# Feature sums of a block in three parts of nine matmuls instead of one run of 27

## The diff under test

The sums of block b-1 are cut by chunks: chunks 0 to 2 of all three stretches after the first pair of block b (and its share of the first product), chunks 3 to 5 after the second pair, and chunks 6 to 8 after the third. The waits for the loads, for `ehot` and for the bank stand ahead of the first part; `e_used` is signalled after the last. The accumulation in the PSUM bank stays open over the windows in between, which write other banks. The sums of the last block, behind the loop, stay in one piece.

```diff
-            def sums(b):
-                for q in range(EPB):
-                    j = b * EPB + q
-                    pe.wait_ge(e_in[j % ERING], 16 * (j // ERING + 1))
-                pe.wait_ge(ehot_ready, b + 1)
-                wait(pe, e_out, b - 1)
-                for i in range(EJ):
+            def sums(b, i0=0, i1=EJ):
+                if i0 == 0:
+                    for q in range(EPB):
+                        j = b * EPB + q
+                        pe.wait_ge(e_in[j % ERING], 16 * (j // ERING + 1))
+                    pe.wait_ge(ehot_ready, b + 1)
+                    wait(pe, e_out, b - 1)
+                for i in range(i0, i1):
                     for q in range(EPB):
                         last = nc.tensor.matmul(psE[b % 2][q * SW:(q + 1) * SW, 0:EA], ehot[b % 2][:, q, i, :],
                                                 ebuf[:, (b * EPB + q) % ERING, i, :], start=i == 0, stop=i == EJ - 1)
-                last.then_inc(e_used, 1)
+                if i1 == EJ:
+                    last.then_inc(e_used, 1)
...
-                    if n == SLOT and b >= 1:
-                        sums(b - 1)
+                    if n <= SLOT and b >= 1:
+                        sums(b - 1, n * EJ // (SLOT + 1), (n + 1) * EJ // (SLOT + 1))
```

## What the kernel has to compute

```python
h = relu(layernorm(x))
for k in range(3):                       # layer 1
    msg = concat([h[dst], h[src], edge_attr, cond]) @ U_W[k].T + U_b[k]
    agg = segment_sum(msg, dst, N)
    h = gru_cell(agg, h, Wih[k], Whh[k], bih[k], bhh[k])
x = x + h
h = relu(layernorm(x))                   # layer 2
w = norm * exp(-(relu(lam) + 1e-4) * dt)
x = x + segment_sum(h[src] * w[:, None], dst, N)
```

## The kernel as it stood

| what | value |
| --- | --- |
| median of 3 runs | 980.45 us (977.88 to 985.66) |
| profiled execution | 979.6 us, span 977.5 us |
| TensorE busy, whole span | 847.4 us (87%) |
| TensorE / VectorE / ScalarE busy, 200 to 250 us | 47.68 / 44.85 / 30.43 us of 50 |
| DMA share, 200 to 250 us | 0.97, 286 GB/s |
| VectorE tile for the sums (`ehot`) | 35 times, 1050 ns median |

### One profiled run, no edit

The page is one execution under the profiler, slowest core; times in us unless marked ns, Lnnn a source line. Parts: engine busy times, 40 slices in busy tenths (PEclk is TensorE's granted clock), DMA queues, the critical chain, the costliest instruction groups (busy, mean ns, idle before and its releaser), DMA issues.

```text
span 977.5 us, 19833 instructions
## 1 busy us (share of the span) xinstructions
PE 847.4 (87%) x8468; PEld 576.7 (59%) x8469; DVE 449.0 (46%) x737; ACT 313.5 (32%) x684; POOL 24.6 (3%) x45
## 2 busy tenths in 40 slices
PE   0165899999699999899689999968999995999997
PEld 0065899999699899745344454534454453444453
DVE  3788899999599899015520111251011127000010
ACT  1464566656365566233310111140011112400000
POOL 4500000000000000000000000000000000000000
PEclk9987999999799999979899999979999997899999
DMA  5445699999789999890014334502435047088761
GB/s 148 129 89 138 204 306 290 294 294 305 225 244 304 300 281 299 274 371 1 1 55 182 119 140 171 185 0 78 159 119 184 0 156 316 2 318 336 289 259 42
DMA packets 162490, 185.84 MB, mean 190 GB/s; under 512 B 128767, under 2 KB 137911, under 8 KB 153301
## 3 DMA queue, kind: packets, MB, share of 16 engines
q1 hardware_dynamic: 155662, 160.46, 50.4%
q10 hardware_dynamic: 5588, 20.96, 5.5%
q0 software_dynamic: 1136, 2.99, 1.1%
HBM read 121.10 MB, written 63.30 MB: 189 GB/s over the span
## 4 chain that ended last, share of the span: by engine, by line
PE 81%; DVE 8%; ACT 4%; issue 2%; SPq 2%; DMA 2%; DVEq 0%; ACTq 0%
PE psum L1387 21%; PE psum L1470 14%; PE psum L1293 10%; PE psum L1249 7%; PE psum L1265 4%; PE psum L1250 4%; PE psum L1251 3%; PE psum L1410 3%; PE psum L1411 3%; PE psum L1400 2%; PE psum L1401 2%; PE psum L1414 2%; PE psum L1402 2%; PE psum L1413 2%; SPq L426 1%
## 5 line engine op out<-in xcount | busy, mean ns | idle before, releaser
L1387 PE MATMUL psum<-area,hp 128*128 128x450 f16 x1050 | 209.6, 360 | 5.3 <-DVE hp L1170 5.3
L1249 PE MATMUL psum<-area 128*128 128x150 bf16 x1050 | 169.8, 237 | 27.6 <-DVE area L968 22.3
L1387 PEld LDWEIGHTS psum<-area,hp 128*128 128x128 bf16 x1050 | 102.2, 98 | 113.0 <-issue 12.0
L1250 PE MATMUL psum<-area 128*128 128x75 bf16 x1050 | 163.7, 203 | 0.9 <-issue 0.9
L1251 PE MATMUL psum<-area 128*128 128x75 bf16 x1050 | 163.0, 200 | 0.0
L1470 PE MATMUL psum<-area,firstAgg 128*128 128x450 f32 x350 | 135.3, 547 | 6.2 <-ACT firstAgg L658 6.2
L968 DVE TENSOR_TENSOR area<-area 128x2280 bf16<-128x2280 bf16 x105 | 140.4, 1338 | 0.0
L700 ACT ACTIVATE area<-psum 128x450 f16<-128x450 f32 x175 | 96.1, 549 | 131.9 <-PE psum L1251 131.9
L1293 PE MATMUL psum<-area,hp 128*128 128x180 f16 (+1 forms) x1350 | 125.8, 240 | 2.8 <-issue 1.6
L1249 PEld LDWEIGHTS psum<-area 128*128 128x128 bf16 x1050 | 103.6, 99 | 33.0 <-DVE area L968 15.4
L1470 PEld LDWEIGHTS psum<-area,firstAgg 128*128 128x128 f32 x350 | 66.6, 191 | 73.8 <-issue 71.6
(11 more groups left out here) (178 smaller groups left out, 735.4 us busy)
## 6 DMA issues: line engine op xcount, KB each, us to landing
w_dram<-area SPq DMA_DIRECT2D x35, 1125.0 KB, 7.7
area<-c_dram SPq DMA_DIRECT2D x14, 2812.5 KB, 9.7
area<-w_dram SPq DMA_DIRECT2D x7, 5625.0 KB, 16.6
x_all<-in_edge_attr SPq DMA_DIRECT2D x105, 288.0 KB, 4.4
c_dram<-area ACTq DMA_DIRECT2D x35, 562.5 KB, 6.9
out<-x_all SPq DMA_DIRECT2D x6, 256.0 KB
rec_dram<-area SPq DMA_DIRECT2D x1, 1171.9 KB
x_all<-in_x SPq DMA_DIRECT2D x1, 832.0 KB
```

Of the source, the lines that this page charges most:

```text
L1249: nc.tensor.matmul(ps, lo, K[:, 0:2, :], start=True, stop=False)
L1250: nc.tensor.matmul(ps[:, 1, :], lo, K[:, 2, :], start=False, stop=False)
L1387: last = nc.tensor.matmul(psP[J % 2][:, 0:HALF], hp[q][:, s, :], strmC[n % 3][:, :, s, :], start=s == 0 and q == 0, stop=s == HI - 1 and q ...
```

## A guess before measuring

The prediction took TensorE to set the building stage's pace, VectorE close behind. Waiting for the third stretch's load was to add 0.8 us a block, 26 us over some 33 blocks, giving 1006 us, range 984 to 1034 us.

## Timing with the edit

Change in run time: +1.5%.

The kernel with the change took 995.92 us (median of 4 runs, 990.75 to 1001.96) against 979.16 us for the one before (977.50 to 985.66): ratio 1.0153, 95% interval 1.0103 to 1.0203, 16.8 us slower. The profiled execution after is the slowest of the four, 1001.96 us, so its trace shows some 6 us more than the median: the last matmul of the sums starts 16.6 us later in it than in the trace before (418.7 against 402.1 us), and what is left of the difference lies behind the building stage, where the granted clock from 420 to 600 us was 0.91 against 0.95.

A forecast was written before the change was run, and what follows sets the result against it.

The forecast's parts named there:

- TensorE paces the stage and the change moves no work off it: Building stage, 200 to 250 us: TensorE busy 47.68 us of 50, VectorE 44.85; the change removes no work.
- The first part would wait for the third load: First part of a block's sums: data there 5.6 to 7.2 us after the previous sums end, TensorE's work near 5.0 us.
- 5.0 us of work stand between the sums and the next: After the change, TensorE has three pairs with products, near 5.0 us, before the next sums; 8.69 us pass there today.
- the need comes 2.4 us earlier: First part of the sums needs the third stretch about 2.4 us earlier: one pair with product, one pair of windows.
- The load is issued 2.4 to 2.8 us after the sums end: SyncE's queue: sums end at 205.59 and 215.45 us, loads are issued at 208.35 and 217.82 us.
- the load wait of 0.8 us a block: New loop of 9.3 to 10.9 us against about 9.0 us; lower half taken, 26 us over some 33 blocks.
- The needed load, the first of three, lands in the lower half of 3.2 to 6.0 us: Loads of edge features land 3.2 to 6.0 us after issue, median 4.4; lower half taken for the first of three.
- A block takes about 9.0 us now: Building stage of the kernel before: about 9.0 us a block, set against a new loop of 9.3 to 10.9 us.
- Each added change of form costs 0.1 us, hidden if TensorE waits: Two added changes between forms of matmul in each block: 0.1 us each allowed, hidden if TensorE waits anyway.
- The time would be 1006 us, in 984 to 1034 us: Whole kernel: 1006 us; chances: faster by over 1% 0.07, within 1% 0.23, slower by over 1% 0.70.

The follow-up runs named there:

- single extra matmuls: Kernel before plus unread 65-column matmuls, bf16 and f32 with 128 or 32 weight columns, between windows of each block's third pair from block 4: 1000.54 us against 975.96 us.

## Review

### Why the change made the kernel slower, and where the prediction held

**The main cause is the early need for the load of a block's third stretch of edge features.** Its buffer slot is free only when the sums before are done, and the first part of the next sums needs it two pairs of windows earlier than the one place did. The early wait alone shows it. With the 27 matmuls left in one place and nothing but the waits ahead of them moved to after the first pair, the kernel took 992.66 us against 975.96 us, 16.7 us slower, as much as the change itself (995.92 against 979.16 us, 16.8 us). With only the wait for this third load put back, it took 978.61 us against 979.61 us: no loss at all. With the waits one pair later it took 982.01 us against 979.61 us, no clear difference.

**The second cause is the extra runs of 32-column matmuls.** Three parts inside the third pair, with almost no earlier need, took 983.53 us against 975.96 us, 7.6 us slower; five parts took 990.85 us, 14.9 us slower. On TensorE each extra run costs 0.23 us: two of them lengthened the most frequent distance of two blocks from 8.56 to 9.02 us. The two causes do not add up, 16.7 and 7.6 us alone but 16.8 us together. Taking the early need away (the parts in one pair) leaves 7.6 us of the loss; taking the runs away (the waits early, one place) leaves all of it. So the early need is the larger of the two.

**Inside the change's own trace the wait for the load is the smaller term.** From the end of one block's sums to the first part of the next, the median block there has 1.1 us to the issue and 3.5 us to the landing, 4.6 us, against 5.0 us of TensorE's work: the load is there in time. TensorE waited for it in five blocks, 3.6 us together. In all, its stage grew by 17.5 us (346.4 against 328.9 us between the end of the first sums and the last): 13.9 us are its own work, chiefly the extra runs, and 3.7 us are stalls. What the early need does beyond the 3.6 us is seen beside the kernel with three parts in one pair: there TensorE's short stops behind a packet of the instruction queue fell from 8.0 to 2.6 us and paid back much of the runs' price; with the change they came to 11.9 us. With the early waits alone they came to 13.1 us, beside 7.9 us of waiting at the load. Why an early wait brings these stops is open, and a kernel with the change and one more slot in the ring was not run.

Point by point:

- *TensorE paces the stage and the change moves no work off it.* Right, but the change adds work: its time without stalls went from 302.8 to 316.7 us from the end of the first sums to the last.
- *The first part would wait for the third load; 5.0 us of work stand between the sums and the next.* Right on the work, 212.14 to 217.16 us in the trace after, 5.02 us; but TensorE waited there in five blocks and not in each. (That the need comes 2.4 us earlier was added up too low: one pair with its product and one pair are 2.6 us by the same rows. The forecast did not use it.)
- *The load is issued 2.4 to 2.8 us after the sums end.* Wrong after the change, and this is the step that made the load wait of 0.8 us a block, 26 us in all, too large: the median is 2.4 us before and 1.1 us after, so issue and landing together take 4.6 us, less than the 5.0 us of work. SyncE stood at the wait in time in nearly every block of both kernels, 2.1 us before the sums ended in the median block before and 3.8 us after. Its waits for the sums (before, then after, 60 to 405 us: us in total, times, longest us):

```profile
SPq L398 <- PE psum L1265: 100.3, 31, 14.0
```

```profile
SPq L398 <- PE psum L1266: 156.1, 32, 12.4
```

  What took the time is the instruction behind the wait, with which SyncE reads the loads' start addresses into registers. It begins 0.05 us after the sums end in both kernels and then takes (before, then after, 130 to 400 us: ns min/median/max):

```profile
L398 SPq TENSOR_LOAD <-eTab x29: 669/2013/2587, 135.7 to 394.5; - x29
```

```profile
L398 SPq TENSOR_LOAD <-eTab x27: 664/746/1454, 135.9 to 393.8; - x27
```

  It takes the longer the sooner it follows the issue of the block's store on the same queue. Over 177 blocks of seven kernels the median is 2.1 us where it starts 2.5 to 3.0 us after that issue has ended, 1.3 us at 3.5 to 4.0 us, and 0.68 us at 4.5 to 5.0 us. The median start was 2.7 us after it in the trace before and 4.5 us in the trace after. No run moved the store, so that it is the cause was not shown.
- *The needed load, the first of three, lands in the lower half of 3.2 to 6.0 us.* Right: 3.1 to 4.6 us, median 3.5 us, where all loads have 4.3 us.
- *A block takes about 9.0 us now.* The median block takes 8.6 us, the mean 9.2 us from the fifth block on.
- *Each added change of form costs 0.1 us, hidden if TensorE waits.* This term was too small and was left out of the sum. It is 0.2 us for a run (0.1 us ahead, 0.1 us behind), 0.23 us with the parts of the sums, and since TensorE waits for the load in five blocks alone, it is paid in nearly every block: 0.46 us for the two runs.
- *The time would be 1006 us, in 984 to 1034 us.* 995.92 us. The direction held, and that the early need for the third load can cost this much is shown. But the sum had one term, waiting at the first part, 26 us, where the trace shows 3.6 us; the extra runs and TensorE's other stops, which the sum did not have, make up the difference. That the time lies in the range is in part luck, as the terms that were off lie on opposite sides.

For the price of a run, the Trainium skill, page "TensorEngine Tiling (Array Packing)", section "Key Properties", says that a change of the tiling mode, not of the tile alone, drains TensorE. The trace with single extra matmuls agrees: both forms of 32 columns paid about 0.2 us between 128-column windows, and both forms of 128 columns did not.

### What to carry to other kernels

Before an operation is started earlier, follow each of its inputs back to what frees its buffer: where the ring is shorter than two full sets, the last slot's load begins at the previous use's end, and the distance from the end of one use to the start of the next is all the latency there is. Read the time from that end to the issue for the new order too: here it fell from 2.4 to 1.1 us. A quick test without moving any work is to move the waits alone. And keep matmuls of a smaller column tile together: in this kernel each extra run of them between full-width ones costs 0.2 us, times 34 blocks.

### What the runs showed of the hardware that was not expected

**Part of TensorE's extra work was paid back in stalls on its own instructions.** The kernel before stops for 0.7 to 1.6 us at points that no data explains, "issue" in the middle of a window or a product, some of them 17.5 us apart (two blocks): at 192.0, 209.5, 317.8, 335.3 and 353.1 us. Each time, a packet of 16 KB on the instruction queue q8 had begun 1.1 to 1.9 us earlier (190.5, 208.1, 315.9, 334.0, 351.9 us) and TensorE went on 1.4 to 1.6 us after the packet ended. In the kernel after, such a stop reads on the chain:

```profile
222.07 2.01 issue
```

Its packet ran from 221.5 to 222.5 us, and TensorE went on at 224.1 us. With three parts in one pair four stops of 0.6 to 0.9 us were left after 130 us (three of them behind such a packet), with five parts none above 0.25 us; with the waits early they were longer, up to 2.4 us. In the traces, then, TensorE's instructions came later than it wanted them, and a steadier, slower TensorE met them in time. That these packets stand behind the block's stores in the DMA engines would fit the DMA share of 0.93 from 100 to 400 us, but no run here moved the stores, so this was not shown.

**The price of an earlier wait is more than the waiting.** With the waits early, 7.9 us were lost where they stand, and the kernel became 16.7 us slower; the stops behind a packet on q8 grew beside them, from 8.0 to 13.1 us. Why they grew stays open. Such stops differ between kernels of the same time too: 2.8 us in the trace with only the third load's wait put back (974.29 us in that execution) and 11.7 us in the one with the waits after the second pair (982.87 us).
